# Heads 0 to 2 of a cross attention in another order on three engines

## The chip, the cores and the metric

The kernel runs on all 8 cores of one Trainium2 chip. Each core computes 128 rows of one batch (two cores per batch), and no core waits for another. The time is that of the slowest core, in device microseconds (us), as the median of several runs. The engines are PE (TensorE), ACT (ScalarE), DVE (VectorE), POOL (GpSimd) and SP (SyncE, which issues the transfers). Each engine runs its own list of instructions in the order in which the program gives them; between engines only semaphores order the work.

## The reference

A decoder layer on x (4, 256, 128): self attention, cross attention to a context of 1601 keys, and a feed-forward part, each behind a layer norm. The change lies in the cross attention:

```python
q = (query @ Wq + bq).reshape(b, sq, 16, 64)
k = (key @ Wk + bk).reshape(b, 1601, 16, 64)
v = (value @ Wv + bv).reshape(b, 1601, 16, 64)
scores = einsum('bqhd,bkhd->bhqk', q, k) / 8.0
out = einsum('bhqk,bkhd->bqhd', softmax(scores), v)
out = out.reshape(b, sq, 1024) @ Wo + bo + residual
```

All of it is float32. The kernel reaches that precision in the products by cutting each operand into a rounded part and a rest (`_hi` and `_lo`) and adding three products.

## The kernel before

The cross attention goes head by head, 16 heads. The key projection is folded into the query, so that a head's 128 queries meet the context itself: `fold_queries(part)` (L515) multiplies queries by the key weights for 3 or 4 heads at a time into the PSUM bank `ps_zy`, ACT rounds the result into `qf_hi` (`round_queries`, L776), and DVE takes the rest `qf_lo` (`query_rest`, L1011). Parts 0 and 1 serve heads 0 and 1, part 2 heads 2, 4 and 6, part 3 heads 3, 5 and 7, parts 4 and 5 the later heads.

A head u then passes through these steps; the short names in brackets are used below.

- PE, `scores(u, c)` (score u.c, L540, L541, L544): 128 queries times the keys of chunk c. The 1601 keys are cut in four chunks of 512, 512, 288 and 289 keys, each with its own PSUM bank of `ps_s`. Every score is three matmuls. It waits until the exponential of the same chunk of the head before has read the bank.
- DVE, `maximum(u, c)` (max u.c, L1023) for each chunk, then three small operations that give the bias of the exponential, `ebias` (bias u, L1026, L1040, L1042).
- ACT, `exps(u, c)` (exp u.c, L798): the exponential into `probs`, with its sum. All four wait for bias u.
- PE, `turn(u, g)` (turn u.g, L553): transposes 512 keys of `probs` (g = 0, 1, 2) or the last 65 (g = 3) into `ps_t`, a pair of banks that the groups take in turn. Turn u.0 needs exp u.0, turn u.1 needs exp u.1, turns u.2 and u.3 need exp u.3. Each waits until the group two before it has left its bank.
- ACT, `round_turned(u, g)` (round u.g, L809) writes `pt_hi`; DVE, `rest_turned(u, g)` (rest u.g, L1051), writes `pt_lo` and so frees the bank.
- PE, `weigh(j, first, last)` (L563): steps of the product of keys and turned weights for a pair of heads, 39 steps per pair.

The order of all this is written out by hand, one list per engine. For each u it begins one head ahead: score u+1.0, turn u.0, score u+1.1, and so on, with pieces of `weigh` for the pair before between them. `SETTLED = 3`: heads 0 to 2 have one order of these pieces, heads 3 to 15 another. Folding parts 4 and 5 lies among the turns of heads 0 and 1. `bk_share` and `copy_share` bring a term of the bias.

Of the kernel before, what the change touches and what calls it, by code (L numbers as in the profile page):

```python
# [20 lines left out]
def decoder_layer(nc, x, mask, ctx_t, ctx_k, pq, pk, pv, po, wq, bq_t, wk_t, bk_t, wv_t, bv_t, wo, bo, gamma, beta,  # L21
# [27 lines left out]
    with ExitStack() as ctx:  # L49
# [311 lines left out]
        def _(pe):  # L361
# [169 lines left out]
            def scores(u, c):  # L531
                last = CUTS[c + 1] if c < CH - 1 else SKP
                keys, dst = slice(CUTS[c], last), ps_s[:, c, 0:last - CUTS[c]]
                first = c == (FIRST_ORDER[0] if u == 0 else 0)
                if first:
# [57 lines left out]
            AV_CUTS = (0, 3, 6, 18, 18, 21, 25, AV_STEPS, AV_STEPS)  # L593
# [12 lines left out]
            for c in FIRST_ORDER:  # L606
                if c == 0:
                    pe.wait_ge(ctx_split, 2)
                if c == CH - 1:
                    pe.wait_ge(qc_act, 4)  # L610
                scores(0, c)
            pe.wait_ge(qflo_done, 1)
            bk_share(0, 4, ps_t[0][:, :])
            pe.wait_ge(vo_cp, 4)
# [3 lines left out]
            cross_q(4, NP, ps_t[1][:, :])  # L618

            for u in range(H):  # L620
                j = u // 2 - 1

                def some(k):
                    if j >= 0:
                        cuts = AV_CUTS if u < SETTLED else SETTLED_CUTS
                        weigh(j, cuts[4 * (u % 2) + k], cuts[4 * (u % 2) + k + 1])

                if u + 1 < H:
                    scores(u + 1, 0)
                    if u == 0:  # L630
                        pe.wait_ge(t_done, 1)
                    turn(u, 0)
                    scores(u + 1, 1)
                    if u == 0:
                        pe.wait_ge(qc_dve, 1)
                    some(0)
                    if u < SETTLED:
                        turn(u, 1)
                        scores(u + 1, 2)
                        scores(u + 1, 3)  # L640
                        some(1)
                    else:
                        scores(u + 1, 2)
                        scores(u + 1, 3)
                        turn(u, 1)
                    if u < SETTLED:
                        turn(u, 2)
                    if u == 0:
                        pe.wait_ge(qflo_done, 4)
                        fold_queries(4)  # L650
                    if u == 1:
                        pe.wait_ge(qflo_done, 5)
                        bk_share(4, NP, ps_z)
                    if u == 1:
                        fold_queries(5)
# [5 lines left out]
                    if u >= SETTLED:  # L661
                        turn(u, 2)
                        some(1)
# [48 lines left out]
        def _(act):  # L712
# [65 lines left out]
            act.wait_ge(wqk_cp, 1)  # L778
            round_queries(0)
            round_queries(1)  # L780
            act.wait_ge(qc_mm, 1)
            act.wait_ge(bias_got, 48)
            for p in range(4):
                cross_bias(p, ps_s[:, CH - 1, p * P:(p + 1) * P])
            act.wait_ge(fold_mm, NP)
            copy_vo(4, NP, 0)
            copy_vo(4, NP, 1)
            round_keys(1)
            round_keys(2)
            round_queries(2)  # L790

# [25 lines left out]

            exps(0, 0)
            round_queries(3)
            for u in range(H):  # L820
                exps(u, 1)
                if u >= SETTLED:
                    exps(u, 2)
                if u > 0:
                    round_turned(u - 1, 3)
                if u % 2 == 0 and u >= 4:
                    copy_z(u // 2 - 2)
                if u < SETTLED:
                    exps(u, 2)
# [6 lines left out]
                if u == 0:  # L836
                    round_queries(4)
                if u == 1:
                    round_queries(5)
# [18 lines left out]
        def _(dve):  # L858
# [162 lines left out]
            def maximum(u, c):  # L1021
                dve.wait_ge(s_mm, CH * u + (FIRST_ORDER.index(c) if u == 0 else c) + 1)
                return dve.tensor_reduce(mx[:, u, c:c + 1], ps_s[:, c, 0:chunk_width(c)], AX.X, ALU.max)  # L1023
# [48 lines left out]
            for c in FIRST_ORDER[:CH - 2]:  # L1072
                maximum(0, c)
            exp_bias(0)
            query_rest(2)

# [3 lines left out]
                              bq_c[:, 4:NP].unsqueeze(2).broadcast_to([P, NP - 4, P]), ALU.add).then_inc(qc_dve, 1)  # L1080
            query_rest(3)
            for u in range(H):
# [4 lines left out]
                if u > 0:  # L1087
                    rest_turned(u - 1, 3)
# [5 lines left out]
                if more:  # L1094
                    exp_bias(u + 1)
                rest_turned(u, 1)
                rest_turned(u, 2)
                if u == 0:
                    query_rest(4)
                if u == 1:  # L1100
                    copy_share(1, 4, NP, ps_z)
                if u == 2:
                    query_rest(5)
# [120 lines left out]
```

## Time and profile before

| what | us |
|---|---|
| median of 3 runs | 154.86 (154.67 to 154.88) |
| profiled execution, whole | 156.34 |
| profiled execution, span of the slowest core (core 3) | 154.7 |
| spans of the other cores | 151.2 to 153.1 |
| PE busy in the span of core 3 | 144.7 (94%) |
| DVE, ACT, POOL busy | 105.1, 94.4, 23.5 |

The profiled execution took 1.6 us more than the span of its slowest core. Its core 3 had a granted TensorE clock of 0.989 on average, core 0 one of 0.998, the others 1.000. The heads in question lie between 39.5 us (score 1.0) and 58.1 us (score 4.0) on core 3. In the timeline a start is that of one instruction, or of the first of several that are merged (x4), and the figure in brackets is the time that the engine was idle before it, with the instruction that ended the wait. A matmul's end is modelled and overlaps the next start, so a wait of PE can be longer than its bracket.

### The profile page before, as it was taken

How to read it: one execution, taken by the hardware profiler on the slowest of the kernel's cores; microseconds unless marked ns; L12 is line 12 of the kernel's file. 1: busy time of each engine (PE TensorE's matmuls, PEld its weight loads, DVE VectorE, ACT ScalarE, POOL GpSimd, SP SyncE). 2: the span in 40 equal slices, each digit the busy share in tenths (PEclk: the TensorE clock that was granted, in tenths of full speed). 3: DMA queues.
4: the chain of work that ended last, by engine and by line, in shares of the span. 5: the costliest groups of instructions: out<-in, count | busy, mean ns of one | idle time of the engine just before them, and what ended most of it. 6: DMA issues, size and time to landing. Idle time of an engine off the chain costs nothing.

```text
span 154.7 us, 3656 instructions; the slowest of 8 cores (151.2 to 154.7 us)
## 1 busy us (share of the span) xinstructions
PE 144.7 (94%) x1058; PEld 128.0 (83%) x1058; DVE 105.1 (68%) x303; ACT 94.4 (61%) x269; POOL 23.5 (15%) x37
## 2 busy tenths in 40 slices
PE   6795997999989999999999999999999999999883
PEld 6673683989868899989989989999999998999452
DVE  1333396537888698896976878778778697544632
ACT  0132478478967865848568587495685866845050
POOL 2503050579884000000000000000000000000000
PEclk9999699999999999999999999999999999999999
DMA  3599998450000000000000000000000000000000
GB/s 102 81 325 304 262 313 195 45 170 0 0 0 2 4 0 0 4 2 0 0 6 0 0 0 4 0 0 6 2 0 0 0 4 0 0 4 2 0 0 17
DMA packets 7136, 7.18 MB, mean 46 GB/s; under 512 B 781, under 2 KB 5966, under 8 KB 7118
## 3 DMA queue, kind: packets, MB, share of 16 engines
q1 hardware_dynamic: 7118, 6.96, 16.4%
q8 instruction: 9, 0.15, 0.4%
q14 instruction: 9, 0.07, 0.1%
HBM read 6.89 MB, written 0.07 MB: 45 GB/s over the span
## 4 chain that ended last, share of the span: by engine, by line
PE 81%; DMA 7%; DVE 4%; issue 3%; SPq 2%; ACT 2%; DVEq 0%; ACTq 0%
PE ps_zy L563 21%; PE ps_t L553 15%; PE ps_s L540 9%; PE ps_s L544 7%; PE ps_s L541 7%; DMA w_wq<-in_wq 7%; PE ps_s L380 3%; PE ps_s L563 3%; PE ps_s L410 2%; PE ps_zy L588 2%; SPq L237 2%; PE ps_zy L520 1%; DVE w_vo L917 1%; PE ps_s L479 1%; ACT w_vo L739 1%
## 5 line engine op out<-in xcount | busy, mean ns | idle before, releaser
L809 ACT ACTIVATE pt_hi<-ps_t 128x512 fp32r<-128x512 f32 x64 | 32.5, 516 | 29.7 <-PE ps_t L553 29.3
L1023 DVE TENSOR_REDUCE mx<-ps_s 128x1 f32<-128x288 f32 (+1 forms) x64 | 35.3, 570 | 14.0 <-PE ps_s L544 13.9
L1051 DVE TENSOR_TENSOR pt_lo<-ps_t,pt_hi 128x512 fp32r<-128x512 f32 x64 | 36.2, 581 | 4.0 <-ACT pt_hi L809 3.8
L798 ACT ACTIVATE probs<-ps_s,ebias 128x512 f32<-128x512 f32 (+1 forms) x64 | 37.5, 595 | 0.5 <-DVE ebias L1042 0.4
L553 PE MATMUL ps_t<-ident,probs 128*128 128x128 f32 (+1 forms) x208 | 32.5, 273 | 0.8 <-DVE pt_lo L1051 0.7
L553 PEld LDWEIGHTS ps_t<-ident,probs 128*128 128x128 f32 (+1 forms) x208 | 25.0, 140 | 4.2 <-issue 2.0
L563 PE MATMUL ps_zy<-pt_hi,keys_hi 128*128 128x256 f32 (+1 forms) x91 | 26.9, 296 | 0.0
L563 PE MATMUL ps_zy<-pt_hi,keys_lo 128*128 128x256 f32 (+1 forms) x91 | 25.7, 283 | 0.0
L563 PE MATMUL ps_zy<-pt_lo,keys_hi 128*128 128x256 f32 (+1 forms) x91 | 25.7, 282 | 0.0
L540 PE MATMUL ps_s<-ctx_hi,qf_hi 128*128 128x288 f32 (+1 forms) x64 | 25.4, 397 | 0.2 <-ACT probs L798 0.2
L544 PE MATMUL ps_s<-ctx_hi,qf_lo 128*128 128x288 f32 (+1 forms) x64 | 22.1, 345 | 0.0
L541 PE MATMUL ps_s<-ctx_lo,qf_hi 128*128 128x288 f32 (+1 forms) x64 | 22.0, 344 | 0.0
L563 PEld LDWEIGHTS ps_zy<-pt_lo,keys_hi 128*128 128x128 f32 (+1 forms) x91 | 17.3, 190 | 0.6
L563 PEld LDWEIGHTS ps_zy<-pt_hi,keys_hi 128*128 128x128 f32 (+1 forms) x91 | 17.1, 188 | 0.6
L563 PEld LDWEIGHTS ps_zy<-pt_hi,keys_lo 128*128 128x128 f32 (+1 forms) x91 | 17.1, 188 | 0.0
L540 PEld LDWEIGHTS ps_s<-ctx_hi,qf_hi 128*128 128x128 f32 x64 | 12.1, 188 | 1.9 <-issue 0.8
L544 PEld LDWEIGHTS ps_s<-ctx_hi,qf_lo 128*128 128x128 f32 x64 | 12.0, 188 | 1.4
L798 ACT ACTIVATION_READ_ACCUMULATOR probs<-ps_s,ebias 128x1 f32 x64 | 13.1, 205 | 0.0
L541 PEld LDWEIGHTS ps_s<-ctx_lo,qf_hi 128*128 128x128 f32 x64 | 12.2, 190 | 0.1
L739 ACT ACTIVATE w_vo<-w_vo,nmx 128x256 f32<-128x256 f32 x16 | 7.9, 495 | 2.9 <-DVE nmx L917 2.9
L907 DVE COPY probs<-ps_s 128x512 f32<-128x512 f32 x4 | 2.8, 692 | 7.1 <-PE ps_s L410 7.1
L386 PE MATMUL ps_t<-fill 128*128 128x128 bf16 x55 | 5.0, 269 | 1.5 <-DVE fill L896 1.5
(174 smaller groups left out, 193.6 us busy)
## 6 DMA issues: line engine op xcount, KB each, us to landing
ctx_raw<-in_ctx_t SPq DMA_DIRECT2D x1, 800.5 KB, 11.0
keys_raw<-in_ctx_k SPq DMA_DIRECT2D x1, 768.0 KB
w_pq<-in_pq SPq DMA_DIRECT2D x2, 256.0 KB, 5.1
w_pk<-in_pk SPq DMA_DIRECT2D x2, 256.0 KB, 7.0
w_pv<-in_pv SPq DMA_DIRECT2D x1, 512.0 KB, 8.8
w_wq<-in_wq SPq DMA_DIRECT2D x1, 512.0 KB, 10.1
w_po<-in_po SPq DMA_DIRECT2D x1, 512.0 KB, 12.2
w_wk<-in_wk_t SPq DMA_DIRECT2D x1, 512.0 KB, 7.8
```

The source lines that it names most:

```text
L380: pe.matmul(bank, ident_b[:, :], blank[:, :], start=True, stop=True)
L386: pe.matmul(ps_t[1][:, 0:P], fill[:, :], fill[:, :], start=True, stop=True)
L540: pe.matmul(dst, qf_hi[:, u, :], ctx_hi[:, keys], start=True, stop=False)
L541: pe.matmul(dst, qf_hi[:, u, :], ctx_lo[:, keys], start=False, stop=False)
L544: pe.matmul(dst, qf_lo[:, u, :], ctx_hi[:, keys], start=False, stop=True).then_inc(s_mm, 1)
L553: mm = pe.transpose(ps_t[g % 2][0:n, (i % 4) * P:(i % 4 + 1) * P], probs[:, u % 2, i * P:i * P + n], ident[:, :])
L563: return pe.matmul(z, c[0:n, i, :], pt[0:n, j % 2, i, :, :].rearrange("p a n -> p (a n)"), start=first, stop=last)
L739: act.activation(turned_sign, turned_sign, ACT.Exp, bias=nmx[:, i:i + 1], scale=-1.0, accum_out=sums_s[:, i:i + 1]).then_inc(es_done, 1)
L798: act.activation(probs[:, u % 2, CUTS[c]:CUTS[c + 1]], ps_s[:, c, 0:w], ACT.Exp, bias=ebias[:, u:u + 1], scale=TEMP, accum_out=sums[:, u, ...
L809: act.activation(hi, src, ACT.Copy).then_inc(pthi_done, 1)
L1023: return dve.tensor_reduce(mx[:, u, c:c + 1], ps_s[:, c, 0:chunk_width(c)], AX.X, ALU.max)
L1051: dve.tensor_tensor(lo, src, hi.bitcast(F32), ALU.subtract).then_inc(ptlo_done, 1)
```

## The change

The lists of the three engines for heads 0 to 2 are written out call by call, in another order; from the loop of u = 3 on they are as before. On PE, turn 0.0 comes ahead of score 1.0, part 4 is folded ahead of turn 0.2, turn 0.3 comes after score 2.0, turns 1.0 and 1.1 stand as a pair after all scores of head 2, turns 1.2 and 1.3 as a pair after the folding of part 5, turns 2.1 and 2.2 as a pair after the scores of head 3. On ACT the exponentials of a head stand closer together, and two roundings of queries (parts 3 and 4) and the rounding of the last keys come between exp 0.3 and exp 1.0. On DVE the maxima of a head stand closer together, and the rests of turned groups behind the bias. No operation is added or removed.

```diff
@@ fold_queries
                 rows = slice(a * DK, (a + 1) * DK)
+                if part < 4:
+                    pe.wait_ge(qc_act, 4)
+                    pe.wait_ge(vo_cp, 4)
+                else:
+                    pe.wait_ge(qc_dve, 1)
+                    pe.wait_ge(qflo_done, part - 1)
...
@@ PE, one of the places
+            scores(1, 3)
+            fold_queries(4)
+            turn(0, 2)
+            scores(2, 0)
+            turn(0, 3)
...
@@ DVE, maximum and exp_bias
+                ins = dve.tensor_reduce(mx[:, u, c:c + 1], ps_s[:, c, 0:chunk_width(c)], AX.X, ALU.max)
+                if c == (CH - 2 if u > 0 else FIRST_ORDER[CH - 2]):
+                    third[u] = mark(ins)
...
-                third = mark(maximum(u, CH - 2 if u > 0 else FIRST_ORDER[CH - 2]))
-                maximum(u, CH - 1)
-                dve.wait_ge(dve_step, third)
+                dve.wait_ge(dve_step, third[u])
```

PE between the last score of head 1 (290 columns, `ps_s`) and the first of head 2 (512 columns), before; L553 is a turn (128x128 x4 the group 0.2, 65x128 the group 0.3), L520 the folding of part 4:

```order
L544 MATMUL ps_s<-ctx_hi,qf_lo 128x290
L553 MATMUL ps_t<-ident,probs 128x128 x4
L520 MATMUL ps_zy<-q_c,w_wk 128x128 x4
L553 MATMUL ps_t<-ident,probs 65x128
L540 MATMUL ps_s<-ctx_hi,qf_hi 128x512
L541 MATMUL ps_s<-ctx_lo,qf_hi 128x512
L544 MATMUL ps_s<-ctx_hi,qf_lo 128x512
```

The same place of PE in the changed kernel, where L526 is the folding, L561 a turn and L548 to L552 a score:

```order
L552 MATMUL ps_s<-ctx_hi,qf_lo 128x290
L526 MATMUL ps_zy<-q_c,w_wk 128x128 x4
L561 MATMUL ps_t<-ident,probs 128x128 x4
L548 MATMUL ps_s<-ctx_hi,qf_hi 128x512
L549 MATMUL ps_s<-ctx_lo,qf_hi 128x512
L552 MATMUL ps_s<-ctx_hi,qf_lo 128x512
L561 MATMUL ps_t<-ident,probs 65x128
```

The folding has moved ahead of turn 0.2, and turn 0.3 behind score 2.0.

ACT from exp 0.3 to exp 1.1, before; L798 is an exponential, L809 the rounding of a turned group, L776 that of folded queries (part 4 here):

```order
L798 ACTIVATE probs,sums<-ps_s,ebias 128x289
L809 ACTIVATE pt_hi<-ps_t 128x4x128 [waits pt_mm] x2
L798 ACTIVATE probs,sums<-ps_s,ebias 128x512 [waits ebias_done]
L776 ACTIVATE qf_hi<-ps_zy 128x4x128 [waits qf_mm]
L798 ACTIVATE probs,sums<-ps_s,ebias 128x512
```

The same stretch of ACT in the changed kernel, where L802 is an exponential, L813 rounds a turned group, L734 keys and L794 folded queries (128x3x128 part 3, 128x4x128 part 4):

```order
L802 ACTIVATE probs,sums<-ps_s,ebias 128x289
L813 ACTIVATE pt_hi<-ps_t 128x4x128 [waits pt_mm]
L734 ACTIVATE keys_hi<-keys_raw 65x128
L794 ACTIVATE qf_hi<-ps_zy 128x3x128 [waits qf_mm]
L794 ACTIVATE qf_hi<-ps_zy 128x4x128 [waits qf_mm]
L813 ACTIVATE pt_hi<-ps_t 128x4x128 [waits pt_mm]
L802 ACTIVATE probs,sums<-ps_s,ebias 128x512 [waits ebias_done]
L802 ACTIVATE probs,sums<-ps_s,ebias 128x512
```

The roundings of parts 3 and 4 now stand ahead of exp 1.0, and exp 1.1 follows it directly.

## Rows read from the trace of the kernel before

**Rows 1.** The list of cores: span and mean granted TensorE clock.
```profile
core 0: 153.1 us, clock 0.998
core 3: 154.7 us, clock 0.989
```

**Rows 2.** Busy us (and count) of PE, PEld, DVE, ACT, POOL by stretch; PEclk; DMA.
```profile
39.50:45.50 6.00, 5.34 (x34) 4.30 (x34) 5.33 (x12) 4.61 (x13) 5.25 (x4) 1.00 0.00 0
45.50:51.80 6.30, 6.17 (x43) 5.18 (x42) 5.42 (x13) 4.66 (x14) 2.40 (x3) 1.00 0.01 4
51.80:58.10 6.30, 6.27 (x45) 5.57 (x44) 4.83 (x14) 4.94 (x14) 0.00 (x0) 1.00 0.00 0
```

**Rows 3.** Timeline of PE, core 3, heads 0 and 1: start, us, instruction.
```profile
39.53 0.48 PE L540 MATMUL ps_s<-ctx_hi,qf_hi 128*128 128x512 f32 x1
...
40.30 0.60 PE L553 MATMUL ps_t<-ident,probs 128*128 128x128 f32 x4
...
40.66 0.48 PE L540 MATMUL ps_s<-ctx_hi,qf_hi 128*128 128x512 f32 x1
...
42.56 0.30 PE L544 MATMUL ps_s<-ctx_hi,qf_lo 128*128 128x290 f32 x1
43.14 0.63 PE L553 MATMUL ps_t<-ident,probs 128*128 128x128 f32 x4 [0.28 <-DVE pt_lo L1051]
43.70 1.16 PE L520 MATMUL ps_zy<-q_c,w_wk 64*128 64x128 f32 x8
45.23 0.29 PE L553 MATMUL ps_t<-ident,probs 128*65 128x128 f32 x1 [0.38 <-DVE pt_lo L1051]
45.50 0.47 PE L540 MATMUL ps_s<-ctx_hi,qf_hi 128*128 128x512 f32 x1
```

**Rows 4.** Timeline of PE, core 3, heads 1 to 3.
```profile
49.13 0.63 PE L553 MATMUL ps_t<-ident,probs 128*128 128x128 f32 x4
49.60 0.95 PE L527 MATMUL ps_zy<-bk_heads,q_c 128*128 128x2 f32 x8
50.48 1.16 PE L520 MATMUL ps_zy<-q_c,w_wk 64*128 64x128 f32 x8
51.56 0.32 PE L553 MATMUL ps_t<-ident,probs 128*65 128x128 f32 x1
51.77 0.47 PE L540 MATMUL ps_s<-ctx_hi,qf_hi 128*128 128x512 f32 x1
...
58.07 0.47 PE L540 MATMUL ps_s<-ctx_hi,qf_hi 128*128 128x512 f32 x1
```

**Rows 5.** Timeline of ACT, core 3, heads 0 to 3.
```profile
40.99 0.60 ACT L809 ACTIVATE pt_hi<-ps_t 128x512 fp32r<-128x512 f32 x1
41.49 0.50 ACT L798 ACTIVATE probs<-ps_s,ebias 128x289 f32<-128x289 f32 x1
...
44.58 0.69 ACT L798 ACTIVATE probs<-ps_s,ebias 128x512 f32<-128x512 f32 x1
45.17 0.19 ACT L798 ACTIVATION_READ_ACCUMULATOR probs<-ps_s,ebias 128x1 f32 x1
...
57.15 0.69 ACT L798 ACTIVATE probs<-ps_s,ebias 128x512 f32<-128x512 f32 x1
```

**Rows 6.** Timeline of DVE, core 3, head 2.
```profile
54.79 0.68 DVE L1051 TENSOR_TENSOR pt_lo<-ps_t,pt_hi 128x512 fp32r<-128x512 f32 x1
```

**Rows 7.** Timeline of PE in the self attention, core 3.
```profile
14.62 0.30 PE L452 MATMUL ps_t<-ident,w_wq 128*128 128x128 f32 x1 [1.80 <-DMA w_wq<-in_wq]
14.76 3.64 PE L410 MATMUL ps_s<-xt,w_pk 128*128 128x256 f32 x8
```

**Rows 8.** The same place on core 6.
```profile
14.40 0.30 PE L452 MATMUL ps_t<-ident,w_wq 128*128 128x128 f32 x1 [1.65 <-DMA w_wq<-in_wq]
14.53 1.95 PE L410 MATMUL ps_s<-xt,w_pk 128*128 128x256 f32 x8
```

**Rows 9.** Core 3 by stretch, columns as in rows 2.
```profile
15.00:16.00 1.00, 1.00 (x3) 0.82 (x3) 0.00 (x0) 0.98 (x4) 0.00 (x0) 0.50 0.92 320
```

More of the change, by code:

```diff
@@ L534, in scores @@
                 first = c == (FIRST_ORDER[0] if u == 0 else 0)
+                if u == 0 and c == CH - 1:
+                    pe.wait_ge(qc_act, 4)
                 if first:
@@ L605, in _ @@
             pe.wait_ge(ctx_split, 1)
[L606 to L611, printed above, removed]
+            scores(0, 2)
+            pe.wait_ge(ctx_split, 2)
+            scores(0, 0)
+            scores(0, 1)
+            scores(0, 3)
+            pe.wait_ge(qc_act, 4)
             pe.wait_ge(qflo_done, 1)
             bk_share(0, 4, ps_t[0][:, :])
-            pe.wait_ge(vo_cp, 4)
             fold_queries(2)
@@ L618, in _ @@
             cross_q(4, NP, ps_t[1][:, :])
-            for u in range(H):
+            pe.wait_ge(t_done, 1)
+            turn(0, 0)
+            scores(1, 0)
+            scores(1, 1)
+            pe.wait_ge(qc_dve, 1)
+            turn(0, 1)
+            scores(1, 2)
+            scores(1, 3)
[3 more added lines that the diff above has]
+            turn(0, 3)
+            scores(2, 1)
+            scores(2, 2)
+            scores(2, 3)
+            turn(1, 0)
+            turn(1, 1)
+            pe.wait_ge(qc_dve, 1)
+            pe.wait_ge(qflo_done, 5)
+            bk_share(4, NP, ps_z)
+            fold_queries(5)
+            turn(1, 2)
+            turn(1, 3)
+            scores(3, 0)
+            scores(3, 1)
+            turn(2, 0)
+            weigh(0, 0, 3)
+            scores(3, 2)
+            weigh(0, 3, 6)
+            scores(3, 3)
+            turn(2, 1)
+            turn(2, 2)
+            weigh(0, 6, 18)
+            turn(2, 3)
+            for u in range(SETTLED, H):
                 j = u // 2 - 1
@@ L624, in some @@
                     if j >= 0:
-                        cuts = AV_CUTS if u < SETTLED else SETTLED_CUTS
-                        weigh(j, cuts[4 * (u % 2) + k], cuts[4 * (u % 2) + k + 1])
+                        weigh(j, SETTLED_CUTS[4 * (u % 2) + k], SETTLED_CUTS[4 * (u % 2) + k + 1])
                 if u + 1 < H:
                     scores(u + 1, 0)
-                    if u == 0:
-                        pe.wait_ge(t_done, 1)
                     turn(u, 0)
                     scores(u + 1, 1)
-                    if u == 0:
-                        pe.wait_ge(qc_dve, 1)
                     some(0)
[L637 to L655, printed above, removed]
+                    scores(u + 1, 2)
+                    scores(u + 1, 3)
+                    turn(u, 1)
                     if u == 3:
@@ L660, in _ @@
                         project(u // 2 - 2)
-                    if u >= SETTLED:
-                        turn(u, 2)
-                        some(1)
+                    turn(u, 2)
+                    some(1)
                     some(2)
@@ L816, in copy_z @@
                                ACT.Copy).then_inc(z_cp, 1)
-            exps(0, 0)
-            round_queries(3)
-            for u in range(H):
-                exps(u, 1)
[L822 to L826, printed above, removed]
+            act.wait_ge(wqk_cp, 1)
+            round_queries(0)
+            round_queries(1)
+            act.wait_ge(qc_mm, 1)
+            act.wait_ge(bias_got, 48)
+            for p in range(4):
+                cross_bias(p, ps_s[:, CH - 1, p * P:(p + 1) * P])
+            act.wait_ge(fold_mm, NP)
+            copy_vo(4, NP, 0)
+            copy_vo(4, NP, 1)
+            round_keys(1)
+            round_queries(2)
+            exps(0, 0)
+            exps(0, 1)
+            round_turned(0, 0)
+            exps(0, 2)
+            exps(0, 3)
+            round_turned(0, 1)
+            round_keys(2)
+            round_queries(3)
+            round_queries(4)
+            round_turned(0, 2)
+            exps(1, 0)
+            exps(1, 1)
+            exps(1, 2)
+            round_turned(0, 3)
+            exps(1, 3)
+            round_turned(1, 0)
+            round_turned(1, 1)
+            exps(2, 0)
+            exps(2, 1)
+            round_turned(1, 2)
+            exps(2, 2)
+            round_turned(1, 3)
+            exps(2, 3)
+            round_turned(2, 0)
+            round_queries(5)
+            round_turned(2, 1)
+            round_turned(2, 2)
+            exps(3, 0)
+            for u in range(SETTLED, H):
+                exps(u, 1)
+                exps(u, 2)
+                round_turned(u - 1, 3)
+                if u % 2 == 0:
                     copy_z(u // 2 - 2)
-                if u < SETTLED:
-                    exps(u, 2)
                 round_turned(u, 0)
@@ L1022, in maximum @@
                 dve.wait_ge(s_mm, CH * u + (FIRST_ORDER.index(c) if u == 0 else c) + 1)
-                return dve.tensor_reduce(mx[:, u, c:c + 1], ps_s[:, c, 0:chunk_width(c)], AX.X, ALU.max)
+                ins = dve.tensor_reduce(mx[:, u, c:c + 1], ps_s[:, c, 0:chunk_width(c)], AX.X, ALU.max)
+                if c == (CH - 2 if u > 0 else FIRST_ORDER[CH - 2]):
+                    third[u] = mark(ins)
+            third = {}
             def first_maxima(u):
@@ L1071, in _ @@
             query_rest(1)
-            for c in FIRST_ORDER[:CH - 2]:
-                maximum(0, c)
+            maximum(0, 2)
+            maximum(0, 0)
+            maximum(0, 1)
+            maximum(0, 3)
             exp_bias(0)
@@ L1080, in _ @@
                               bq_c[:, 4:NP].unsqueeze(2).broadcast_to([P, NP - 4, P]), ALU.add).then_inc(qc_dve, 1)
-            query_rest(3)
-            for u in range(H):
+            maximum(1, 0)
+            rest_turned(0, 0)
+            maximum(1, 1)
+            maximum(1, 2)
+            maximum(1, 3)
+            exp_bias(1)
+            rest_turned(0, 1)
+            query_rest(3)
+            rest_turned(0, 2)
+            query_rest(4)
+            maximum(2, 0)
+            rest_turned(0, 3)
+            maximum(2, 1)
+            maximum(2, 2)
+            maximum(2, 3)
+            exp_bias(2)
+            rest_turned(1, 0)
+            rest_turned(1, 1)
+            copy_share(1, 4, NP, ps_z)
+            rest_turned(1, 2)
+            maximum(3, 0)
+            maximum(3, 1)
+            rest_turned(1, 3)
+            rest_turned(2, 0)
+            maximum(3, 2)
+            maximum(3, 3)
+            exp_bias(3)
+            rest_turned(2, 1)
+            rest_turned(2, 2)
+            query_rest(5)
+            for u in range(SETTLED, H):
                 more = u + 1 < H
```

29 lines of the change are left out of this document (3 added, 26 removed).

## The prediction

> **What bounds the kernel now.** I read the list of cores first, then the busy times by stretch, then the timelines of PE, ACT and DVE in heads 0 to 3. Core 3 is the slowest core of the profiled execution, and its mean clock is the lowest [rows 1]; why is seen further down. In the stretches of heads 0, 1 and 2 PE is busy for 5.34 of 6.00 us, 6.17 of 6.30 and 6.27 of 6.30 [rows 2]: the cross attention is bound by PE, and only in these first heads does it wait. So what the change can win lies between score 1.0 at 39.53 [rows 3] and score 4.0 at 58.07 [rows 4], 18.54 us; from there on all lists are as they were. The busy times leave 0.66 + 0.13 + 0.03 = 0.82 us idle there. The waits are longer than that, since the ends of matmuls are modelled: in head 0, turn 0.2 starts at 43.14, while the last matmul of score 1.3 started at 42.56 and needs about 0.15 (290 columns, by the 0.77 of a whole 512-column score of three matmuls, 39.53 to 40.30 [rows 3]), so PE stood for 0.43; turn 0.3 starts at 45.23, while the folding begun at 43.70 takes 1.08 (50.48 to 51.56 in head 1 [rows 4]), so another 0.45. Both waits are for DVE, which frees the turned banks. Score 4.0 is also held: exp 3.0 starts at 57.15 [rows 5], its sum is out 0.78 later (44.58 to 45.17 + 0.19 for exp 1.0 [rows 5]), and PE follows 0.14 after that (45.36 to 45.50 [rows 3]), which gives 58.07, the measured start. So at the end of the stretch the chain through bias 3 and exp 3.0 decides, not PE's own work.
>
> **The change part by part.** It removes and adds no operation, so PE's work in the stretch stays, and the question is only where it waits. Nothing ahead of 39.53 moves but the rounding of the last 65 keys, for which only `weigh` waits, in head 2, after 51.77 [rows 4]. The two pairs of waits in `fold_queries` are for things long done at each call (queries' roundings and copies that earlier waits on PE already covered), so I put them at nothing: each is one test ahead of a matmul, and behind it are queued the turns. If they did cost, it would be under 0.1 us.
>
> *First part, to score 2.0.* Turn 0.0, four scores and turn 0.1 come in another order, but they are the same six pieces, and none has to wait: exp 0.0 and exp 0.1 run back to back on ACT. They end at 42.56 + 0.15 = 42.71 [rows 3], as before. Then comes the folding, 1.08 [rows 4], so turn 0.2 starts at 43.79 and not at 43.14. ACT rounds it 0.69 after its start (40.30 to 40.99 [rows 3, 5]), at 44.48, and only behind this stands exp 1.0: 0.50 later (40.99 to 41.49 [rows 5]), at 44.98. Ahead of it on ACT the rounding of part 4 starts when the folding is done, 42.71 + 1.16 + 0.09 = 43.96, and is over by 44.48, so it costs nothing here. Bias 1 is no later than before, since DVE has no more work ahead of it than it had, and before it let exp 1.0 start at 44.58 [rows 5]. So exp 1.0 now waits for its place in ACT's queue and comes 0.40 later. PE has nothing to do meanwhile: score 2.0 starts at 44.98 + 0.78 + 0.14 = 45.90 instead of 45.50, and turn 0.3, 0.21 (51.56 to 51.77 [rows 4]), is still to do. **This one wait takes the place of the two removed**, and PE is 0.61 behind.
>
> *Second part, to turn 1.2.* What DVE frees comes early enough now, because turns 1.0 and 1.1 stand behind all the scores. From 45.90 PE runs through: score 2.0, turn 0.3, score 2.1 (0.77 + 0.21 + 0.77), scores 2.2 and 2.3 (578 columns, by the same rate 0.85), turns 1.0 and 1.1 (0.36 by 40.30 to 40.66 [rows 3], and 0.47 by 49.13 to 49.60 [rows 4]), the share (0.88, 49.60 to 50.48) and the folding of part 5 (1.08). The sum is 5.39, so turn 1.2 starts at 51.29.
>
> *Third part, the chain to score 4.0.* Turn 2.0 needs the bank of turn 1.2: rounding on ACT 0.69 after the turn's start, 0.60 long, then about 0.10 to DVE (an estimate, from the 0.09 from the end of turn 0.0 to its rounding), rest 1.2 of 0.68 [rows 6], and 0.14 to PE. That is 2.21, so turn 2.0 starts at 53.50; PE itself would be there after 0.36 + 0.21 + 0.77 + 0.77 = 2.11. Rest 2.0 follows another 0.69 + 0.60 + 0.10 = 1.39 later, at 54.89. Before, rest 2.0 started at 54.79 [rows 6], and behind it DVE had the same list as now: max 3.2, max 3.3, bias 3. From that rest to score 4.0 it took 58.07 - 54.79 = 3.28 [rows 4, 6]. The new start of score 4.0 is thus 54.89 + 3.28 = 58.17, against 58.07: **0.10 us later**. From there PE is the bound again (6.27 busy of 6.30 already in head 2 [rows 2]), and the shift goes through to the end.
>
> *Bounds.* The pairs of turns are the one thing for which the rows show nothing alike: two in a row could cost 0.36 each at the least and 0.60 each (the length of one of them) at the most; the three places are worth -0.1 to +0.4 against the 0.83 and its like that I used. I stay near the low end, since every turn in the rows lets the next matmul in after 0.36 to 0.47. The handovers (0.69, 0.14, 0.10) occur nine times in the chain; if each were off by 0.03 the same way, that is 0.27 either way.
>
> *The clock.* The new wait is one piece: from the end of turn 0.2, 43.79 + 0.60 = 44.39, to 45.90, 1.51 us with PE idle. On core 3 a wait of 1.80 us was followed by half the granted clock, 0.50 from 15 us on [rows 7, 9], so 1.2 of 2.4 GHz; the eight matmuls behind it took 3.64 us where core 6 took 1.95 after a wait of 1.65 that left its clock whole [rows 7, 8]. That drop is why core 3 is the slowest. The Trainium skill, page "TensorE: Matmul & The Clock Gate", section "HAM oscillation — how this bites in real kernels", says that idle gaps between bursts of matmuls throttle the engine and that the next burst then starts slow, which speaks against gathering waits in one place. By that rule the time would be the one of the third rival below; the trace agrees as far as core 3 goes, and core 6 shows a gap longer than the one here that did no harm.
>
> **The sum.** Profiled execution 156.34 + 0.10 = 156.44. The median of 154.86 lies 1.48 below the profiled one, and a drop of the clock as on core 3 explains it in size; the change shifts every core alike, so the median goes to 154.86 + 0.10 = **154.96 us**.
>
> **The rivals.**
> 1. *Faster: the long chain is shorter than I have it.* The waits that remain are 1.51 at score 2.0, 0.10 at turn 2.0 and about 0.25 at score 4.0 behind exp 3.0. If rest 1.2 and bias 3 come in time, PE is alone at 58.17 - 0.10 - 0.25; if exp 1.0 also comes with its bias, at 44.58 and not 44.98, the whole gives 0.75 less and 154.2, and half of it, the likelier, 154.55. For it: DVE has rests moved out of the way of the maxima. Against: exp 1.0 stands behind turn 0.2 by the list, and turn 0.2 behind the folding.
> 2. *Slower: pairs of turns.* If each pair costs near the upper bound, and ACT starts each rounding only when the one before has ended (0.60 instead of 0.50), PE is later by 0.3 to 0.6: 155.25 to 155.6. It decides from 0.2 us more than summed, because the chain and not PE's slack then sets score 4.0. Against: the rows show ACT starting 0.10 ahead of each end.
> 3. *Slower: the clock falls in the new wait* on at least one of the eight cores. Price 3.64 - 1.95 = 1.69 [rows 7, 8]: 156.65. It decides where the wait, with its surroundings, comes between the 1.65 that was harmless and the 1.80 that was not; I expect 1.51.
> 4. *The change does not do what it says*, since the waits merely move: that is my forecast, and its size is what is uncertain.
>
> **How the numbers follow.** A difference under 0.2% (0.31 us) can't be told from none here. Forecast 154.65 to 155.25: 0.62. Rival 1: 0.16. Rival 2: 0.12. Rival 3: 0.10. The range leaves out rival 3 and the far half of rival 1: 154.4 to 155.6. Faster 0.16, same 0.62, slower 0.22.
>
> **What would show it.** In the changed profile the wait of PE between turn 0.2 and score 2.0, put down to exp 1.0, should be the longest one, at about 1.5 us; the waits for `pt_lo` at turns 0.2 and 0.3 should be gone. Exp 1.0 should start directly behind the rounding of group 0.2. From score 1.0 to score 4.0 (turn 0.0 to score 4.0 now) should take 18.64 us against 18.54. The forecast is wrong if exp 1.0 follows its bias instead, if another wait of over 0.3 us appears in heads 1 or 2, or if the granted clock falls near 45 us on some core.

## The result and the profile after

The changed kernel takes 156.39 us in the median (156.13 to 156.68) against 154.87 (154.67 to 155.22) for the kernel before on the same chip: a ratio of 1.0098, 95% interval 1.0078 to 1.0118. It is slower by 1.5 us. The forecast of 154.96 and its range, 154.4 to 155.6, both missed it. (In some executions, whatever the kernel, half of the chip runs slower; the ratios leave such executions out, and the counts of cores below leave out such halves, which is why a ratio can differ from that of two medians.)

The list of cores of the changed kernel's profile, which answers to [rows 1], already says what kind of loss this is:

```profile
core 0: 153.2 us, clock 0.989
core 1: 152.4 us, clock 1.000
core 2: 153.5 us, clock 0.989
core 3: 153.1 us, clock 1.000
core 4: 154.7 us, clock 0.989
core 5: 154.4 us, clock 0.987
core 6: 155.0 us, clock 0.987
core 7: 153.4 us, clock 0.989
```

Before, core 3 alone had a mean clock of 0.989. Now six cores of eight have 0.987 to 0.989. The timeline of PE on core 1, whose clock stayed whole, shows the changed order as it was meant (it answers to [rows 3, 4]):

```profile
41.39 0.66 PE L561 MATMUL ps_t<-ident,probs 128*128 128x128 f32 x4
43.56 0.47 PE L548 MATMUL ps_s<-ctx_hi,qf_hi 128*128 128x512 f32 x1 [1.50 <-ACT probs L802]
...
47.83 1.16 PE L526 MATMUL ps_zy<-q_c,w_wk 64*128 64x128 f32 x8
48.92 0.76 PE L561 MATMUL ps_t<-ident,probs 128*128 128x128 f32 x5
...
51.21 0.63 PE L561 MATMUL ps_t<-ident,probs 128*128 128x128 f32 x4
...
55.90 0.47 PE L548 MATMUL ps_s<-ctx_hi,qf_hi 128*128 128x512 f32 x1
```

The first row is turn 0.2, the second score 2.0, held for 1.50 us by exp 1.0. The waits for `pt_lo` at turns 0.2 and 0.3 are gone. Here is the same place on core 6, the slowest:

```profile
41.37 1.16 PE L526 MATMUL ps_zy<-q_c,w_wk 64*128 64x128 f32 x8
42.46 0.66 PE L561 MATMUL ps_t<-ident,probs 128*128 128x128 f32 x4
44.62 0.47 PE L548 MATMUL ps_s<-ctx_hi,qf_hi 128*128 128x512 f32 x1 [1.51 <-ACT probs L802]
44.92 0.39 PE L549 MATMUL ps_s<-ctx_lo,qf_hi 128*128 128x512 f32 x1
...
45.51 0.78 PE L548 MATMUL ps_s<-ctx_hi,qf_hi 128*128 128x512 f32 x1
46.09 0.63 PE L549 MATMUL ps_s<-ctx_lo,qf_hi 128*128 128x512 f32 x1
```

The wait is the same to 0.01 us, yet under 1 us later each 512-column matmul takes 0.63 to 0.78 instead of 0.39 to 0.47. Core 6 by stretch, columns as in [rows 2]:

```profile
43.60:45.20 1.60, 0.58 (x3) 0.53 (x4) 1.60 (x3) 1.60 (x6) 1.45 (x2) 1.00 0.00 0
45.20:48.70 3.50, 3.50 (x14) 3.04 (x13) 2.08 (x6) 1.18 (x5) 1.49 (x2) 0.51 0.02 5
48.70:60.00 11.30, 11.13 (x81) 9.97 (x80) 8.88 (x22) 8.51 (x24) 0.00 (x0) 1.00 0.00 1
```

The granted clock is half (1.2 of 2.4 GHz) in the middle stretch, and PE is busy through all of it: it does its work slowly there.

To compare cores that start the cross attention at different times, I measured one stretch on every core: from the start of the last `cross_q` (eight matmuls, L511) to the start of score 4.0. The kernel before needs 19.67 to 19.70 us on all eight cores. The changed one needs 19.94 on cores 1 and 3 and 21.26 to 21.36 on the other six. So **the order itself costs 0.26 us, and the fall of the clock another 1.40** (1.32 to 1.42) on each core that it meets; the time is that of the slowest core.

ACT on core 1 (answering to [rows 5]) shows why exp 1.0 is late:

```profile
41.56 0.60 ACT L794 ACTIVATE qf_hi<-ps_zy 128x512 fp32r<-128x512 f32 x1 [0.72 <-PE ps_zy L526]
42.15 0.60 ACT L813 ACTIVATE pt_hi<-ps_t 128x512 fp32r<-128x512 f32 x1
42.64 0.68 ACT L802 ACTIVATE probs<-ps_s,ebias 128x512 f32<-128x512 f32 x1
```

ACT rounds part 4, then group 0.2, and only then comes exp 1.0, though DVE had its bias ready 0.72 earlier:

```profile
41.71 0.21 DVE L1079 TENSOR_SCALAR ebias<-nb,t_bk 128x1 f32<-128x1 f32 x1
```

That end, 41.92, against 42.64. The time in which PE stands still is thus made by the order on ACT, not by a late maximum.

### The profile page after: what moved, and what is told of

It reads as the page before. It is cut to its first block, busy times and chain, and to the rows that moved or that the text cites. A ratio compares the mean times of both kernels' runs of the same rounds, so it can differ in the third digit from the quotient of the medians.

```text
span 155.0 us, 3664 instructions; the slowest of 8 cores (152.4 to 155.0 us)
## 1 busy us (share of the span) xinstructions
PE 143.6 (93%) x1058; PEld 128.1 (83%) x1058; DVE 105.3 (68%) x303; ACT 94.2 (61%) x269; POOL 23.5 (15%) x37
## 4 chain that ended last, share of the span: by engine, by line
PE 80%; DMA 7%; issue 3%; DVE 3%; ACT 3%; SPq 2%; DVEq 0%; ACTq 0%
PE ps_zy L571 21%; PE ps_t L561 15%; PE ps_s L548 8%; PE ps_s L552 7%; PE ps_s L549 7%; DMA w_wq<-in_wq 7%; PE ps_s L380 3%; PE ps_s L571 3%; PE ps_zy L526 2%; PE ps_zy L596 2%; SPq L237 2%; DVE w_vo L952 1%; PE ps_s L479 1%; PE ps_s L410 1%; ACT probs L802 1%
## 5 line engine op out<-in xcount | busy, mean ns | idle before, releaser
L813 ACT ACTIVATE pt_hi<-ps_t 128x512 fp32r<-128x512 f32 x64 | 32.2, 515 | 31.1 <-PE ps_t L561 30.9
L802 ACT ACTIVATE probs<-ps_s,ebias 128x512 f32<-128x512 f32 (+1 forms) x64 | 37.4, 593 | 0.0
L561 PE MATMUL ps_t<-ident,probs 128*128 128x128 f32 (+1 forms) x208 | 32.4, 275 | 0.2
L561 PEld LDWEIGHTS ps_t<-ident,probs 128*128 128x128 f32 (+1 forms) x208 | 25.1, 141 | 3.0 <-issue 0.7
L548 PE MATMUL ps_s<-ctx_hi,qf_hi 128*128 128x288 f32 (+1 forms) x64 | 25.6, 401 | 1.7 <-ACT probs L802 1.7
L552 PE MATMUL ps_s<-ctx_hi,qf_lo 128*128 128x288 f32 (+1 forms) x64 | 22.7, 355 | 0.0
L549 PE MATMUL ps_s<-ctx_lo,qf_hi 128*128 128x288 f32 (+1 forms) x64 | 22.6, 353 | 0.0
L548 PEld LDWEIGHTS ps_s<-ctx_hi,qf_hi 128*128 128x128 f32 x64 | 12.5, 195 | 3.5 <-issue 2.5
L552 PEld LDWEIGHTS ps_s<-ctx_hi,qf_lo 128*128 128x128 f32 x64 | 12.5, 195 | 1.5
L802 ACT ACTIVATION_READ_ACCUMULATOR probs<-ps_s,ebias 128x1 f32 x64 | 13.0, 204 | 0.0
```

The costliest lines, as they stand in the source:

```text
L561: mm = pe.transpose(ps_t[g % 2][0:n, (i % 4) * P:(i % 4 + 1) * P], probs[:, u % 2, i * P:i * P + n], ident[:, :])
L802: act.activation(probs[:, u % 2, CUTS[c]:CUTS[c + 1]], ps_s[:, c, 0:w], ACT.Exp, bias=ebias[:, u:u + 1], scale=TEMP, accum_out=sums[:, u, ...
L813: act.activation(hi, src, ACT.Copy).then_inc(pthi_done, 1)
```

## The experiments

The theories. **By length** (A in the expectations): the clock falls because the one wait is too long. **By sum** (A2): it falls because too much idle time lies close together, however it is cut. **By rows** (E): what stands around the wait decides too, above all the folding, whose matmuls use 64 of PE's 128 rows; C asks the same of the transposes, and D says that nothing but idle time counts. **By order** (B): the clock is a side matter and the pairs of turns, or the late exp 1.0, cost the time. For each kernel I give the stretch defined above, on cores with whole and with fallen clock, and over all its executions the falls: the share of cores whose mean clock was 0.984 to 0.991, which is what one fall leaves. This mark does not say where in the kernel the clock fell; only the profiled execution shows that. In the changed kernel's two profiles all 11 marked cores fell at score 2.0. For the kernel before, over all comparisons below, that share is 12 of 552 (2%). For the changed kernel it is 18 of 32 in the first comparison.

### Turn 0.2 ahead of the folding

The first three lines are PE's, the rest ACT's.

```diff
-            fold_queries(4)
             turn(0, 2)
+            fold_queries(4)
...
-            round_queries(4)
             round_turned(0, 2)
             exps(1, 0)
+            round_queries(4)
```

> The changed kernel with one part of it undone: turn 0.2 stands ahead of the folding of part 4 again, and the rounding of part 4 behind exp 1.0. Then exp 1.0 starts with its bias, about 0.45 us earlier, and the folding fills the time, so the wait at score 2.0 shrinks from 1.51 to about 0.9 us. Theory A: clock whole, score 4.0 comes about 0.3 us earlier than on the cores of the changed kernel that kept their clock, 154.8 us. Theory B (pairs of turns and the rest of the order cost): above 155.8 us.

Measured: 156.06 us, ratio 1.0087 (1.0054 to 1.0120). The wait is one of 1.04 us. Cores with whole clock need 19.53 us, 0.15 less than before the change; but three of eight fell (cores 0, 2 and 7), and these need 21.05 to 21.08. Over all executions the mark gives 7 of 44, which is too low: this kernel and the next ran on another chip, where several cores had a granted clock of 0.81 somewhere between 17 and 34 us as well (means near 0.98 stand beside the kernel before there too). So of the three fallen cores only core 2 has the mark, with 0.988; the others have 0.970 and 0.981. Core 0:

```profile
41.77 1.16 PE L526 MATMUL ps_zy<-q_c,w_wk 64*128 64x128 f32 x8
43.97 0.47 PE L548 MATMUL ps_s<-ctx_hi,qf_hi 128*128 128x512 f32 x1 [1.04 <-ACT probs L802]
44.28 0.39 PE L549 MATMUL ps_s<-ctx_lo,qf_hi 128*128 128x512 f32 x1
...
45.12 0.66 PE L548 MATMUL ps_s<-ctx_hi,qf_hi 128*128 128x512 f32 x1
45.57 0.63 PE L549 MATMUL ps_s<-ctx_lo,qf_hi 128*128 128x512 f32 x1
```

A better order and a wait shorter by a third still give a slower kernel. 1.04 us is enough at this place, so a threshold between 1.65 and 1.80, as I had read it from the self attention, is not the rule.

### The kernel before, with the folding ahead of turn 0.2

The loops of before are written out as lists; in them two pieces move, on PE and on ACT.

```diff
-            turn(0, 2)
             fold_queries(4)
+            turn(0, 2)
             turn(0, 3)
...
+            round_queries(4)
             round_turned(0, 2)
             exps(1, 0)
-            round_queries(4)
```

> The kernel before with only one piece of the change: the folding of part 4 ahead of turn 0.2, and its rounding ahead of that of group 0.2. Turn 0.3 stays ahead of score 2.0, so that the idle time, about as long in sum as in the changed kernel, is cut in two: about 0.9 us ahead of turn 0.3 and 0.4 us ahead of score 2.0. Theory A, one long wait decides: clock whole, 0.35 us for the order, 155.2 us. Rival A2, the idle time in sum decides: cores fall as in the changed kernel, 156.6 us.

Measured: 156.63 us, ratio 1.0128 (1.0072 to 1.0183). The stretch is 20.20 to 20.23 on six cores, 0.53 over the kernel before, and 21.62 and 21.74 on the two that fell. On core 0 the idle time comes in two pieces, with turn 0.3 between:

```profile
43.61 0.30 PE L561 MATMUL ps_t<-ident,probs 128*65 128x128 f32 x1 [0.70 <-DVE pt_lo L1088]
44.42 0.51 PE L548 MATMUL ps_s<-ctx_hi,qf_hi 128*128 128x512 f32 x1 [0.51 <-ACT probs L802]
44.73 0.62 PE L549 MATMUL ps_s<-ctx_lo,qf_hi 128*128 128x512 f32 x1
```

Neither piece is over 0.70 us, and the clock fell (5 of 32 by the mark, too low here as well: of the two cores that fell, core 6 has a mean of 0.983). So moving this one folding, without any of the pairs, brings both kinds of loss: the order's and the clock's. And a single wait need not reach 1.04 us for it.

### Work in the wait: 14 and 5 fill matmuls

PE gets small bf16 matmuls that nobody reads, in the bank of turn 0.1, which is why it waits for `ptlo_done` first. The second kernel has `fillers(5)` in the same place.

```diff
             turn(0, 2)
+            pe.wait_ge(ptlo_done, 2)
+            fillers(14)
             scores(2, 0)
```

> The changed kernel with 14 small bf16 matmuls of zeros on TensorE between turn 0.2 and score 2.0, in the bank of turn 0.1, after a wait for rest 0.1 that frees it. That rest ends about 0.65 us after turn 0.2 has been issued, the 14 take about 0.8 us, so the wait of 1.51 us becomes one of about 0.4 us and one of about 0.1 us. Nothing else moves. Theory A (the idle time of TensorE at this place lets the clock fall): no core falls in heads 1 and 2, 19.94 us from the last projection of queries to score 4.0 on every core, 155.1 us. Theory B (the loss is the order's own, or the clock falls there for another reason): 156.4 us.

> As the run before with 5 such matmuls, 0.28 us: the wait of 1.51 us is cut into one of about 0.4 us and one of about 0.7 us, 1.1 us in sum. Theory A1, only the length of a single wait counts: 0.7 us is what no core fell for so far, so clock whole and 155.1 us. Theory A2, the idle time of the whole stretch counts: like the two runs before this with 1.04 us and with 0.70 + 0.51 us, two or three of eight cores fall in an execution, about 156.1 us.

Measured: with 14, ratio 1.0014 (0.9977 to 1.0050), stretch 19.90 to 19.94 on all eight cores, falls 1 of 60. With 5, ratio 1.0057 (1.0031 to 1.0082), stretch 19.90 to 19.95 or, on three cores, 21.35, falls 13 of 76. Core 1 with 14:

```profile
43.38 0.94 PE L386 MATMUL ps_t<-fill 128*128 128x128 bf16 x14 [0.63 <-DVE pt_lo L1090]
44.26 0.47 PE L548 MATMUL ps_s<-ctx_hi,qf_hi 128*128 128x512 f32 x1
```

and with 5:

```profile
42.50 0.44 PE L386 MATMUL ps_t<-fill 128*128 128x128 bf16 x5 [0.61 <-DVE pt_lo L1090]
43.39 0.76 PE L548 MATMUL ps_s<-ctx_hi,qf_hi 128*128 128x512 f32 x1 [0.45 <-ACT probs L804]
43.95 0.63 PE L549 MATMUL ps_s<-ctx_lo,qf_hi 128*128 128x512 f32 x1
```

This is the plainest of the tests. The fill does no useful work and score 2.0 starts no earlier; what disappears is the fall, and 1.3 us with it (the ratio is 1.0014 and not 1.0098). What is left (19.92 against 19.69) is the order's share. With 5, the longest single wait is the same as with 14 (0.61 and 0.63 us), but a second one of 0.45 stands close behind, and the clock falls again: the length of the longest single wait does not decide alone. The two kernels differ in the idle time in sum and in the work that fills it; the runs do not part these two.

### Head 0 as before, the rest of the change kept

Turns 0.0, 0.2 and 0.3 on PE, and up to score 2.0 ACT and DVE as well, are back in their old places; the pairs in heads 1 and 2 and the nearer exponentials and maxima stay.

```diff
+            scores(1, 0)
             turn(0, 0)
-            scores(1, 0)
             scores(1, 1)
...
-            fold_queries(4)
             turn(0, 2)
-            scores(2, 0)
+            fold_queries(4)
             turn(0, 3)
+            scores(2, 0)
             scores(2, 1)
```

> Only the other half of the change: head 0 in the order of before up to score 2.0, from there the changed order (turns 1.0 and 1.1 in a pair behind the scores of head 2, 1.2 and 1.3 behind the folding of part 5, 2.1 and 2.2 in a pair, maxima and exponentials closer together). Summed from the rows it should be 0.1 us faster than before up to score 4.0, its waits in head 0 are those of before, so by theory A no core falls and the time is 154.8 us. Theory B, pairs of turns and closer exponentials cost by themselves: above 155.5 us.

Measured: ratio 0.9993 (0.9972 to 1.0014), stretch 19.67 to 19.69, falls 0 of 72. The pairs of turns cost nothing and bring nothing up to score 4.0. All of the loss, 0.26 and 1.40, comes from what the change does between the last `cross_q` and score 2.0.

### The same once more, and turns 0.0 to 0.2 as ordinary matmuls

The changed kernel ran again, without an edit, beside two variants. In the first, the twelve transposes of turns 0.0 to 0.2 are float32 matmuls with the same result, each of which the profile counts as two; this asks whether transposes count less for the clock.

```diff
-                    mm = pe.transpose(dst, src, ident[:, :])
+                    if u == 0 and g < 3:
+                        mm = pe.matmul(dst, src, ident[:, :], start=True, stop=True)
+                    else:
+                        mm = pe.transpose(dst, src, ident[:, :])
```

> The changed kernel as it is, beside the two that follow, to count on how many cores the clock falls in more executions. Of the 32 cores of the four executions so far 18 have a mean clock of 0.987 to 0.989, the mark of one stretch of 3.4 us at half the clock. Both theories: about half of the cores again, 156.4 us.

> The changed kernel with turns 0.0, 0.1 and 0.2 made as ordinary float32 matmuls with the identity and not in the transpose form. The values are the same; each 128x128 block then takes two matmul instructions and not one. The wait at score 2.0 stays at 1.5 us, since exp 1.0 still stands behind turn 0.2. What is asked is why 1.0 to 1.5 us of idle time lets the clock fall here and 1.65 or 2.03 us in the self attention did not. Theory C (transposes count little as activity, so the surroundings of the wait are what differs): hardly any core falls, and the time is 155.1 us plus up to 1.3 us for the longer turns, with clocks of 1.000. Theory D (transposes count as any matmul): about half of the cores fall, as without the edit, and the time is 157 us or more.

Measured: the changed kernel 1.0099 (1.0069 to 1.0128), falls 34 of 84, with the first comparison 52 of 116 (45%). With ordinary matmuls 1.0145 (1.0087 to 1.0203), since each turn is longer (whole-clock cores need 21.37), the wait still 1.51, falls 8 of 40 (20%, against 34 of 84 or 40% on the same chip), three of eight in the profile. That is fewer, but the clock still falls: transposes may have a part, and they are not the cause alone. The run does not settle how large a part, since it also makes PE busy for longer ahead of the wait.

### The folding over all 128 rows

```diff
                 rows = slice(a * DK, (a + 1) * DK)
+                if part == 4:
+                    rows = slice(0, P)
```

The heads of part 4 (8, 10, 12 and 14) then take in their neighbours' product too, so this kernel's values are not the reference's.

> The changed kernel with the folding of part 4, which lies right ahead of turn 0.2 and the wait, over all 128 rows of the array and not over 64; its results, and with them heads 8, 10, 12 and 14, are then not the reference's, all else and all durations stay. Theory E (the half-filled matmuls count little as activity): fewer cores fall than the half of them in the changed kernel, 155.1 to 155.8 us. Theory D (what counts is only whether TensorE is busy): half of the cores, 156.4 us.

Measured: 154.52 us, ratio 0.9990 (0.9955 to 1.0025). Core 7:

```profile
40.64 1.06 PE L528 MATMUL ps_zy<-q_c,w_wk 128*128 128x128 f32 x8
41.53 0.60 PE L563 MATMUL ps_t<-ident,probs 128*128 128x128 f32 x4
43.69 0.47 PE L550 MATMUL ps_s<-ctx_hi,qf_hi 128*128 128x512 f32 x1 [1.56 <-ACT probs L804]
...
44.49 0.48 PE L550 MATMUL ps_s<-ctx_hi,qf_hi 128*128 128x512 f32 x1
44.81 0.39 PE L551 MATMUL ps_s<-ctx_lo,qf_hi 128*128 128x512 f32 x1
```

The stretch by windows on the same core:

```profile
42.10:43.70 1.60, 0.04 (x2) 0.04 (x1) 1.56 (x4) 1.60 (x5) 1.25 (x2) 1.00 0.00 0
43.70:47.20 3.50, 3.50 (x23) 3.08 (x23) 3.27 (x8) 2.04 (x8) 2.34 (x2) 1.00 0.02 5
```

This run surprised me most. The wait is *longer* than in the changed kernel, 1.56 us, and PE's busy time ahead of it shorter, and the clock holds: falls 2 of 88, against 34 of 84 for the changed kernel on the same chip. Compare the first window's row with core 6 above, where 1.51 us of waiting was followed by half the clock. The edit is four matmuls (the profile counts eight) of 128 rows instead of 64 just ahead; with it all that follows comes 0.3 us earlier. So idle time and the half-filled folding work together; with either away the clock stayed. What about the folding does it is not shown by this one run: the edit fills the rows and makes the folding shorter at once. It also showed a second thing: the eight let turn 0.2 start after 0.89 us (40.64 to 41.53), not after 1.09 (41.37 to 42.46 on core 6 above). They also start 0.14 us after the last matmul of score 1.3, not 0.22 to 0.23, and the stretch falls from 19.94 to 19.63.

### Another order: all scores of head 1 first

If exp 1.0 is late because of its place on ACT, the scores and the exponential should go ahead of the turns and roundings. This kernel puts scores 1.0 to 1.3 ahead of turns 0.0 and 0.1, bias 1 ahead of the rests, and exp 1.0 directly behind the rounding of group 0.1. Heads 1 and 2 follow the same pattern. The three pieces are PE's, ACT's and DVE's.

```diff
-            turn(0, 0)
             scores(1, 0)
             scores(1, 1)
-            turn(0, 1)
             scores(1, 2)
             scores(1, 3)
+            turn(0, 0)
+            turn(0, 1)
             fold_queries(4)
...
+            round_turned(0, 0)
             round_turned(0, 1)
-            round_keys(2)
-            round_queries(3)
-            round_queries(4)
-            round_turned(0, 2)
             exps(1, 0)
+            round_queries(4)
             exps(1, 1)
+            round_turned(0, 2)
...
-            rest_turned(0, 0)
             maximum(1, 1)
             maximum(1, 2)
             maximum(1, 3)
             exp_bias(1)
+            rest_turned(0, 0)
```

> Another order for heads 0 to 2, made to have no wait above 0.3 us on TensorE: all four scores of head 1 first, then turns 0.0 and 0.1, the folding of part 4, turn 0.2; on ScalarE the rounding of part 4 behind exp 1.0; bias 1 ahead of every rest of a turned group on VectorE. Summed from the rows, exp 1.0 starts with bias 1 at once and score 4.0 comes 0.8 us earlier than before. Theory A: no core falls, 154.1 us. Theory B: no better than before, since scores in a row and turns in a row only move the waits.

> The order with the scores of head 1 first, once more and without the filled folding, beside the two runs above: 19.17 us from the last projection of queries to score 4.0, 153.96 us, no fallen clock.

Measured: 153.96 us, ratio 0.9950 (0.9933 to 0.9967); on another chip 154.30, ratio 0.9978 (0.9952 to 1.0003); falls 3 of 144 in the two together, the kernel before's own share. The stretch is 19.14 to 19.18 on all cores, 0.52 under the kernel before and 0.78 under the changed one. Core 0:

```profile
41.08 1.16 PE L526 MATMUL ps_zy<-q_c,w_wk 64*128 64x128 f32 x8
42.35 0.63 PE L561 MATMUL ps_t<-ident,probs 128*128 128x128 f32 x4
42.73 0.48 PE L548 MATMUL ps_s<-ctx_hi,qf_hi 128*128 128x512 f32 x1
```

The same folding with the same 64 rows runs here, and score 2.0 follows turn 0.2 after 0.38 us. Exp 1.0 (ACT at 41.78) runs under the folding. With no wait, half-filled rows do no harm. This order is faster than the changed kernel, and against the kernel before it gains 0.5% in the first comparison, whose interval lies wholly under 1, and 0.2% in the second, whose interval just includes 1.

### Filling the rows without changing the result

Zero-padded copies of the weights (made by POOL in a free buffer) let the folding of parts 4 and 5 run over 128 rows, first in the order just shown, then in the kernel before.

```diff
+            for a in range(2):
+                rows = slice(a * DK, (a + 1) * DK)
+                pool.tensor_copy(w_wk_half[a][rows, :, :], w_wk[rows, 4:NP, :]).then_inc(half_done, 1)
...
+                        mm = pe.matmul(qf_bank(part)[:, j * P:(j + 1) * P], w_wk_half[a][:, j, :],
+                                       q_c[:, p0 + j, :], start=True, stop=True)
```

> The order with the scores of head 1 first, and the folding of parts 4 and 5 over all 128 rows, this time with the same values: GpSimd copies the key weights of these heads into two tiles whose other half it has set to zero, in its idle time before 36 us. With the rows filled, the folding took 0.89 us to the next instruction and not 1.08. Theory E (half-filled matmuls cost time and activity): two times 0.19 us less on TensorE, of which the order gives 0.1 to 0.3 us on to score 4.0: 153.7 us, no core with a fallen clock. Rival: the order is bound by exp 1.0 and exp 2.0, so nothing changes, 153.96 us; or the copies on GpSimd delay the split context or keys, above 154.2 us.

> The kernel before with the same filled folding of parts 4 and 5 and nothing else. Its waits in heads 0 and 1 are for rests of turned groups and not for the folding, so TensorE only waits longer in head 0 and gains in head 1: up to 0.2 us from the last projection of queries to score 4.0 (19.5 us against 19.69), 154.6 us. Rival: no difference, 154.8 us.

Measured: 157.56 us, ratio 1.0170 (1.0097 to 1.0242), and 157.72, ratio 1.0164 (1.0092 to 1.0236). The shorter folding hardly counts: 19.13 to 19.16 against 19.17, since exp 1.0 and not PE sets score 2.0, and 19.59 to 19.64 against 19.69. The loss lies elsewhere, ahead of the stretch. The rival had a delay by the copies on POOL; what came is another. PE on core 7 of the first:

```profile
31.56 0.30 PE L620 MATMUL ps_t<-ident,xn 128*128 128x128 f32 x1 [2.15 <-DVE xn L1037]
```

DVE there, with its one long row:

```profile
28.89 2.52 DVE L1037 TENSOR_SCALAR xn<-x,mv,rstd 128x128 f32<-128x128 f32 x1 [0.60 <-POOL rstd L284]
```

and POOL:

```profile
28.24 0.55 POOL L284 TENSOR_TENSOR rstd<-var,nhalf 128x1 f32<-128x1 f32 x1 [0.88 <-DVE var L930]
28.99 2.34 POOL L322 TENSOR_TENSOR ctx_lo<-ctx_raw,ctx_hi 128x1024 fp32r<-128x1024 f32 x1 [0.20 <-POOL rstd L284]
```

The kernel before does the same two things on core 7, and there DVE needs 0.34:

```profile
28.01 0.34 DVE L986 TENSOR_SCALAR xn<-x,mv,rstd 128x128 f32<-128x128 f32 x1 [0.60 <-POOL rstd L282]
...
28.45 2.36 POOL L318 TENSOR_TENSOR ctx_lo<-ctx_raw,ctx_hi 128x1024 fp32r<-128x1024 f32 x1 [0.54 <-POOL rstd L282]
```

In the kernel before POOL's subtraction starts 0.44 us after DVE's operation, and in the padded one 0.10 after it. DVE's operation then ends at 31.41, POOL's at 31.33: it looks as if DVE were kept out until POOL was done. The Trainium skill, page "SBUF — State Buffer", section "Who interferes with whom", says that DVE in one of its 2-port modes, which `tensor_scalar` can enter, and GpSimd contend for one pair of ports, that whoever issues first has it for the whole instruction, and that the other fully blocks. The trace agrees with the standing still, 2.52 us in place of 0.34; by the start times of the rows DVE was the first here, so they don't show who issued first. I have this from two kernels and their timelines, and no run that tests it alone; why POOL started earlier behind `rstd` stays open too. The wait of 2.15 us was followed by a fall of the clock at 30.7 to 33.3 us on five of eight cores in the profile of the first, and over all executions 19 of 40 and 21 of 36 cores carry the mark of one fall. These two runs therefore say nothing about falls at score 2.0.

## Why the prediction was wrong

*The step that failed is the clock*, where the forecast set it aside: "core 6 shows a gap longer than the one here that did no harm", and rival 3's "it decides where the wait, with its surroundings, comes between the 1.65 that was harmless and the 1.80 that was not", with a chance of 0.10. The mechanism stood there, with its place and nearly its price; the point from which it decides was wrong. The runs put in its place:

- At this place 1.04 us in one piece is enough, and so is 0.70 + 0.51 and 0.61 + 0.45; 0.63 alone is not (1 of 60).
- The threshold came from two waits in the self attention, where other work stands around them, and even there it does not hold: a wait of 1.80 us was followed by a fall in the kernel before, those of 2.02 and 2.41 us in the last section were not. With the folding over 128 rows 1.56 us was harmless (2 of 88) where 1.51 with 64 rows was not (52 of 116). I wrote "with its surroundings" and then compared lengths only.
- It is a chance per core, and eight cores draw: in each of the 14 executions of the changed kernel that the counts cover whole, at least one core carries the mark. At 45% a core, all eight stay whole in under one execution of a hundred (0.55 to the eighth power), if they are independent; at 17% (`fillers(5)`) in 22 of a hundred. One core that was spared, as core 6 in [rows 8], is no proof of safety.

The Trainium skill, page "TensorE: Matmul & The Clock Gate", section "HAM oscillation — how this bites in real kernels", says that gaps between bursts throttle the engine again. The trace agrees in kind, with the 0.51 behind the 1.51 us on core 6. It was the warning against this change, and I weighed one counter-example over it.

*The price* was 1.69, from [rows 7, 8]; it came out as 1.40 (21.26 to 21.36 against 19.94). In the self attention the slow stretch had another mix of work behind it, which may be why; no run tests it. Rival 3's time, 156.65, stands 0.26 over the measured 156.39.

*The order's share* was +0.10 and came out as +0.26. Counted from the last `cross_q` (38.39 on the core of [rows 3]), score 2.0 came at 7.60 (forecast 7.51), turn 1.2 at 12.96 (12.90), turn 2.0 at 15.25 (15.11), score 4.0 at 19.94 (19.78). The first 0.09 is mainly one term: I let the rounding of part 4 cost nothing, but it ends when group 0.2 could start, and that rounding starts 0.76 after its turn (41.39 to 42.15), not 0.69. The next is the pair of handovers from turn 1.2 to turn 2.0, 2.29 instead of 2.21. Both lie within the bound of 0.27 that I had given to handovers. Three slips of mine are small: 578 columns are 0.87 us by the rate used, not 0.85; half of rival 1's gain gives 154.59, not 154.55; and the bound of -0.1 to +0.4 for the pairs of turns holds for one pair, not for three. The pair of turns 1.0 and 1.1 took 0.88, summed as 0.83.

*What held*: exp 1.0 directly behind the rounding of group 0.2; the one wait in place of two, 1.50 and 1.51 against 1.51; the waits for `pt_lo` gone; the pairs of turns free, as the run with head 0 restored shows; from rest 2.0 to score 4.0 3.26 (core 1, 52.64 to 55.90) against 3.28; no new wait in heads 1 and 2. The sentence on what would make the forecast wrong named "if the granted clock falls near 45 us on some core", and that is what happened.

*Still open*: what exactly makes the clock fall. The runs show two things that raise the chance, idle time close together and matmuls over half the rows, and one that may (transposes). They give no rule by which the next order could be priced without a run.

## What to carry to other kernels

Where short waits stand near each other in a kernel bound by TensorE, price a fall of the clock beside them, with its chance per core taken over all the cores, before counting tenths of a microsecond of order; and take the surroundings (half-filled matmuls, transposes), not only the length, from the row that you compare with. Ask first whose place in a queue makes the wait: here the exponential that PE waited for stood behind a rounding that nobody needed yet, and an order with the scores and it further forward won 0.52 us of the stretch where the pairs of turns won nothing. Where the order can't be mended, cheap fill matmuls in the wait bought back 1.3 us.

## What was unexpected in the hardware

- A wait of 1.04 us, or two of 0.61 and 0.45, can be followed by half the granted clock on some cores (three of eight in each profile), at about 1.4 to 1.5 us each in these heads; in the self attention a wait of 2.02 us on the changed kernel's core 6 and one of 2.41 us on core 0 of the second run of the order with the scores first (rows below, PE) were followed by no fall.

```profile
14.97 0.30 PE L452 MATMUL ps_t<-ident,w_wq 128*128 128x128 f32 x1 [2.02 <-DMA w_wq<-in_wq]
15.16 0.30 PE L452 MATMUL ps_t<-ident,w_wq 128*128 128x128 f32 x1 [2.41 <-DMA w_wq<-in_wq]
```

- Four float32 matmuls of 128 columns (eight in the profile) over 64 rows hold PE for 1.09 us, over 128 rows for 0.89: half the work took longer.
- A DVE operation of 0.34 us took 2.52 when POOL's 2.34 us subtraction began 0.10 us after it.
